# Issuing seven input loads from GpSimd's queue, gated on a vector-engine semaphore, in place of SyncE's queue

### What does this kernel compute?

```python
pos = (adj > 0).astype(x.dtype)
neg = (adj < 0).astype(x.dtype)
node_support = concatenate([pos @ x, neg @ x], axis=1)
node_output = node_support @ node_weight + node_bias
edge_output = (adj @ x) @ edge_weight + edge_bias
out = layernorm(x + relu(node_output) + edge_output)      # x: 8192 x 128, adj: 8192 x 8192
```

### What was edited?

The seven loads of `x_stage` are taken out of SyncE's order. GpSimd, which before only set three constants, issues them after those: each waits until VectorE has split the unit three ahead of the piece's first use (`lo_ready`), and from the third on until the buffer's last piece has been split (`x_lo_ready`). SyncE keeps the three head pieces of `x`, in the same places as before, and every load of `adj`.

```diff
+X_LEAD = 3
 ...
         @block.sync
         def _(sp):
             def load_x(n):
-                if n < X_HEAD:
-                    sp.dma_start(x_raw(n), x[:, slice(*x_pieces[n])]).then_inc(x_head_loaded[n], 16)
-                    return
-                if n - X_HEAD >= X_RING:
-
-                    sp.wait_ge(x_lo_ready, n - X_RING + 1)
-                sp.dma_start(x_raw(n), x[:, slice(*x_pieces[n])]).then_inc(x_loaded[(n - X_HEAD) % X_RING], 16)
+                sp.dma_start(x_raw(n), x[:, slice(*x_pieces[n])]).then_inc(x_head_loaded[n], 16)
 ...
-                if g + 2 < ALL:
-                    for n in range(x_needed(g + 1, TILES) if g else x_needed(0, TILES), x_needed(g + 2, TILES)):
+                if g == 0:
+                    for n in range(x_needed(0, TILES), X_HEAD):
                         load_x(n)
 ...
         @block.gpsimd
         def _(pool):
 ...
             pool.memset(ones_row[:], 1.0).then_inc(constants_set, 1)
+            for n in range(X_HEAD, len(x_pieces)):
+
+                pool.wait_ge(lo_ready, through(x_first[n][0] - X_LEAD))
+                if n - X_HEAD >= X_RING:
+
+                    pool.wait_ge(x_lo_ready, n - X_RING + 1)
+                pool.dma_start(x_raw(n), x[:, slice(*x_pieces[n])]).then_inc(x_loaded[(n - X_HEAD) % X_RING], 16)
```

### Where does the old version spend its time?

How to read it: one execution, slowest core, us unless ns; L and a number is a source line. 1 busy time by engine, 2 the same in 40 slices (tenths; PEclk the granted TensorE clock), 3 DMA queues, 4 the chain that set the end, 5 groups by cost and what they waited for, 6 DMA issues and landing times.

```text
span 168.7 us, 1898 instructions; the slowest of 8 cores (166.1 to 168.7 us)
## 1 busy us (share of the span) xinstructions
PE 157.8 (94%) x700; PEld 128.0 (76%) x700; DVE 133.0 (79%) x129; ACT 132.9 (79%) x121; POOL 0.5 (0%) x7
## 2 busy tenths in 40 slices
PE   7379999999999999999999999999999999999970
PEld 2057688888888888888888888888889888888860
DVE  1083999997999799999789988888778979982344
ACT  4071999998999898999799999889889099995020
POOL 1000000000000000000000000000000000000000
PEclk9956999999999999999999999999999999999996
DMA  3899999899389989889999878675767707100002
GB/s 22 121 335 290 349 364 317 278 336 348 150 320 322 290 294 338 295 228 279 341 306 297 291 262 262 251 260 225 249 249 251 245 4 251 64 0 0 0 0 72
DMA packets 7919, 38.62 MB, mean 229 GB/s; under 512 B 866, under 2 KB 1764, under 8 KB 4452
## 3 DMA queue, kind: packets, MB, share of 16 engines
q1 hardware_dynamic: 7904, 38.47, 70.6%
q10 hardware_dynamic: 4, 0.00, 0.0%
HBM read 37.95 MB, written 0.52 MB: 228 GB/s over the span
## 4 chain that ended last, share of the span: by engine, by line
PE 86%; DMA 6%; SPq 3%; DVE 2%; ACT 1%; issue 1%; DVEq 0%
PE edge_ps L548 17%; PE edge_ps L550 17%; PE edge_ps L549 17%; PE mask_ps L537 16%; PE mask_ps L538 16%; DMA raw<-adj 6%; SPq L263 3%; PE edge_out_ps L556 1%; PE node_out_ps L556 1%; DVE adj_lo L401 1%; SPq L242 1%; ACT adj_hi L328 1%; PE mask_ps L556 0%; DVE normed L455 0%; DVE summed L436 0%
## 5 line engine op out<-in xcount | busy, mean ns | idle before, releaser
L401 DVE TENSOR_TENSOR adj_lo<-raw,adj_hi 128x2048 fp32r<-128x2048 f32 (+2 forms) x39 | 74.4, 1906 | 5.3 <-ACT adj_hi L328 4.9
L328 ACT ACTIVATE adj_hi<-raw 128x2048 fp32r<-128x2048 f32 (+2 forms) x39 | 62.4, 1606 | 16.3 <-DMA raw<-adj 13.4
L319 ACT ACTIVATE relu_out<-raw 128x2048 bf16<-128x2048 f32 x32 | 60.7, 1897 | 0.0
L537 PE MATMUL mask_ps<-mask,x_hi 128*128 128x512 f32 x128 | 50.8, 397 | 4.1 <-DVE mask L394 4.1
L394 DVE TENSOR_SCALAR mask<-raw 128x2048 fp32r<-128x2048 f32 (+2 forms) x39 | 40.3, 1032 | 16.6 <-DMA raw<-adj 8.6
L548 PE MATMUL edge_ps<-adj_hi,x_hi 128*128 128x512 f32 (+1 forms) x132 | 51.5, 390 | 0.4 <-DVE adj_lo L401 0.4
L549 PE MATMUL edge_ps<-adj_lo,x_hi 128*128 128x512 f32 (+1 forms) x132 | 51.0, 386 | 0.0
L550 PE MATMUL edge_ps<-adj_hi,x_lo 128*128 128x512 f32 (+1 forms) x132 | 51.0, 386 | 0.0
L538 PE MATMUL mask_ps<-mask,x_lo 128*128 128x512 f32 x128 | 50.5, 395 | 0.0
L537 PEld LDWEIGHTS mask_ps<-mask,x_hi 128*128 128x128 f32 x128 | 24.4, 191 | 9.8 <-issue 4.8
L548 PEld LDWEIGHTS edge_ps<-adj_hi,x_hi 128*128 128x128 f32 x132 | 25.2, 191 | 6.1 <-DVE adj_lo L401 1.2
(11 more groups left out here) (36 smaller groups left out, 28.9 us busy)
## 6 DMA issues: line engine op xcount, KB each, us to landing
raw<-adj SPq DMA_DIRECT2D x27, 1024.0 KB, 6.8
raw<-adj SPq DMA_DIRECT2D x8, 512.0 KB, 12.0
x_stage<-x SPq DMA_DIRECT2D x7, 512.0 KB, 8.9
raw<-adj SPq DMA_DIRECT2D x4, 256.0 KB, 8.2
x_own<-x SPq DMA_DIRECT2D x1, 256.0 KB, 7.1
out<-normed SPq DMA_DIRECT2D x1, 256.0 KB, 2.0
out<-normed SPq DMA_DIRECT2D x2, 128.0 KB, 1.7
x_own<-x SPq DMA_DIRECT2D x1, 192.0 KB, 8.0
```

The costliest lines, as they stand in the source:

```text
L319: act.activation(relu_out[:, g % 2], raw[:, g % RAW_RING], ACT.Relu, scale=NEG_SCALE, accum_out=neg_sums[:, g:g + 1]).then_inc(negatives_a ...
L328: act.activation(adj_hi[:, g % SPLIT_RING, span], raw[:, g % RAW_RING, span], ACT.Copy).then_inc(hi_ready, 1)
L401: dve.tensor_tensor(adj_lo[:, g % SPLIT_RING, span], raw[:, g % RAW_RING, span], adj_hi[:, g % SPLIT_RING, span].bitcast(F32), ALU.subtrac ...
L537: pe.matmul(into[:], x_tile(x_hi, u, t), mask_unit[:, cols(t, t + 1)], start=first, stop=False)
```

### How fast was the old version?

| | before |
|---|---|
| time, median of 3 runs (lowest to highest) | 170.66 us (170.48 to 172.27) |
| the profiled execution's own time | 170.53 us |
| its span on the slowest core | 168.7 us |
| PE busy | 157.8 us (94%) x700 |
| DVE busy | 133.0 us (79%) x129 |
| ACT busy | 132.9 us (79%) x121 |
| POOL busy | 0.5 us x7 |
| the chain that ended last | PE 86%; DMA 6%; SPq 3%; DVE 2%; ACT 1%; issue 1% |

### What happened to the run time?

Run time went up by 4.5%.

The changed kernel takes 179.34 us (median of 4 runs, 177.9 to 180.66) beside 170.88 us before on the same chip: a ratio of 1.0449, 95% interval 1.0378 to 1.0519. It is 4.5% slower. Every core grew longer, by different amounts: 166.1 to 168.7 us before, 169.8 to 178.8 us after (profiled executions). In some executions the cores of one die run longer than those of the other; the ratios leave these out, and the profiled execution of the changed kernel, 180.66 us, is one of them.

What follows compares the result with a forecast made beforehand. The prediction took TensorE to bound the kernel. It priced the freer SyncE queue at 0 and a first-piece stall at 0 to 0.5 us: 170.66 + 0.2 = 170.9 us, range 170.0 to 173.4.

Steps and rivals of the forecast that it cites:

- TensorE bounds the kernel: From about 18.5 us to the tail TensorE streams a unit every 4.54 us, after its last wait for data.
- a freer SyncE queue: Seven issues of some 0.4 us and 1.5 us of waiting leave SyncE's queue; no TensorE wait hangs on them: 0.
- The first piece must land within 6.5 us of its release: Before units 4 and 5 are rounded: landing needed by about 26.7 us, estimated 5 to 7 us, stall 0 to 0.5 us.
- The room: At unit 5: remainder done at 35.7 us before the change, wanted by TensorE at 37.7 us, leaving 2.0 us.
- The rival named: First piece needs 8.9 us, lands at 29.1 us, stalls TensorE 2.4 us: 173.1 us; slower by over 1%: 0.32.
- The fall of the clock: On top of the 173.1 us: more time if the idle engine's clock falls as after 8 us; no size given.
- the other pieces have more room: Second piece, released near 35.7 us, is rounded at 41.4 us with some 2.8 us to spare; later ones still more.

### Why was the prediction wrong?

The forecast was 170.9 us, in effect no change; the kernel came out 4.5% slower. The main cause is the moment of release: in the changed kernel VectorE's split of the unit three ahead comes only about 4.8 us before ScalarE is ready for the piece, and the piece needs about 8 us (up to 9.2) to land. ScalarE, which works in order, waits 2.3 to 4.4 us for five of the seven pieces on the slowest core; VectorE waits for ScalarE, and TensorE runs dry. Released one unit sooner, from the same queue, the kernel took 171.19 us, 1.0028 (0.9987 to 1.0069) of the time before. Released three units ahead but from SyncE's queue it took 181.71 us. So the new queue is not the main cause.

Point by point:

- TensorE bounds the kernel, and nothing is to be gained from a freer SyncE queue, priced at 0. This held: with the pieces on GpSimd and four units of lead, SyncE is as free of them as in the change, and the time is that of before within 0.7%.
- The first piece must land within 6.5 us of its release at 20.2 us, and was estimated at 5 to 7 us. This term was mis-sized: on the slowest core it took 29.3 - 20.1 = 9.2 us. The row of the same 512 KB in SyncE's queue, 8.9 us, was at hand and was set aside as the cost of standing in line. Moving the issue to a queue of its own did not shorten it: in the 2 us from 22 to 24 us the engines moved 0.41 MB for SyncE's queue and nothing for GpSimd's, and the piece's data flowed only from 24 us on. The room was also a little smaller than 2.0 us: unit 4's first half comes ahead of unit 5, and before, its remainder was done at 30.63 us and wanted at 31.35 + 4 x 0.227 = 32.26 us, 1.6 us later.
- The rival named was this first piece at 8.9 us, 2.4 us of stall, 173.1 us. For that piece it was right: TensorE waited 1.33 + 0.91 us at unit 4, where the piece is first used. As a time it was too small, because it counted one piece. With only the first piece late the kernel lost 0.9% (2.1% by the median of all executions); with only the first piece early, and the six others late, it lost 4.3%. The fall of the clock that it named as an addition did not cause the 4.5%: on the slowest core the clock granted after 20 us is 1.00 (the upper of its two levels, 2.4 GHz), and of the eight cores only core 3 had a lower granted clock after 20 us, 0.76 from 31 to 38 us.
- That the other pieces have more room is the step that failed: the second was given 2.8 us to spare, the later ones more. The 2.8 us are in the trace of before: unit 8's remainder is done at 46.16 + 2.29 = 48.45 us and wanted at 49.48 + 8 x 0.227 = 51.30 us. But with a release at 35.7 us and the rounding at 41.37 us they let the piece land 8.5 us after its release, less than the 8.9 us of SyncE's row; in the changed kernel it took 9.0 us. And the room was read in a kernel without such waits and treated as available every time, while it is a stock that comes back slowly. ScalarE needs about 3.70 us for a unit (starts of 35.95, 39.65 and 43.34 us in the changed kernel's trace) and TensorE 4.54 us, so the stock grows by 0.84 us a unit, 3.4 us in four, less 0.95 us for rounding the piece itself: 2.4 us. The waits for the first three pieces, four units apart, were 4.07, 4.27 and 4.42 us; what is more than the stock TensorE pays, at each of them.

These are the rows of the kernel before (rounding of the second piece, remainders of units 8 and 9, start of unit 8 on TensorE):

```profile
41.37 1.05 ACT L313 ACTIVATE x_hi<-x_stage 128x1024 fp32r<-128x1024 f32 x1
...
46.16 2.29 DVE L401 TENSOR_TENSOR adj_lo<-raw,adj_hi 128x2048 fp32r<-128x2048 f32 x1
...
49.48 0.39 PE L537 MATMUL mask_ps<-mask,x_hi 128*128 128x512 f32 x1
...
49.86 2.29 DVE L401 TENSOR_TENSOR adj_lo<-raw,adj_hi 128x2048 fp32r<-128x2048 f32 x1 [0.27 <-ACT adj_hi L328]
```

The whole can be read as a loop, and in this form could have been worked out from the trace of before. The release waits for VectorE's split, the split waits for ScalarE's rounding, and that stands behind the last piece. Before, VectorE ended the split of unit 9, which releases the third piece in the change, at 49.86 + 2.29 = 52.15 us, 10.8 us after the second piece's rounding began; with 8.9 us to land, that is an estimate of 19.7 us for four units. In the changed kernel the second piece's rounding starts at 49.52 us, the third's release follows 11.1 us later (60.60) and its landing 9.2 us after that (69.81): 20.3 us, where TensorE needs 4 x 4.54 = 18.2 us. So four units cost 2.1 us more than they should, the first two times, and TensorE's four-unit steps to units 16 and 20, 19.4 and 19.1 us, about 1 us each. With one unit more of lead the release comes 3.7 us sooner in the loop, 20.3 - 3.7 = 16.6 us, which is below TensorE's 18.2 us, and TensorE paces the kernel again. The run with four units of lead shows it: 43.29 - 26.61 = 16.7 us from the first piece's rounding to the second's on its slowest core, with ScalarE ahead of TensorE.

That the queue makes little difference fits what the Trainium skill's page "Trainium Kernel Development and Optimization", section "Key Constraints", says: loads issued from different engines run on the same 16 DMA engines and interleave. The runs agree: in GpSimd's queue the piece took 8.0 us in the median and in SyncE's, released as late or later, 8.1 us.

### What carries over to other kernels?

When a load is tied to an event instead of a place in an order, measure two times in the trace: from that event to the first engine that wants the data, not to the engine that bounds the kernel, and from issue to landing under the kernel's own traffic. If the second is longer, follow the loop from landing to next release; if its period exceeds that of the bounding engine, the loss recurs in every round, and spare work ahead hides only a part of it. A lead of one more unit, 3.7 us here, was the difference between 4.5% and nothing. More was not better: five units instead of four took 1.0106 of the time before, for a reason that was not tried by itself.

### What did the hardware show that was not expected?

A load in a queue of its own did not start at once. These are the transfers by queue (packets, MB, share of the 16 engines' time) in the 2 us from 22, from 24 and from 26 us in the changed kernel, whose first piece was released at 20.12 us (q1 is SyncE's queue, q0 GpSimd's):

```profile
q1 hardware_dynamic: 111, 0.41, 95.8%
...
q1 hardware_dynamic: 122, 0.42, 67.9%
q0 software_dynamic: 42, 0.17, 30.0%
...
q1 hardware_dynamic: 82, 0.48, 57.1%
q0 software_dynamic: 91, 0.34, 43.8%
```

Some 4 us passed before a packet of the piece moved, of which GpSimd's issuing instruction covers 1.01 us; once it moved, the two queues shared the engines. In half-microsecond stretches of this core's trace the second, third and fifth pieces, too, moved their first packet 4 to 4.5 us after their release. The sixth began 1.5 us after its release, when SyncE's queue had run empty, and the seventh 1.0 us after. Full engines alone are not the reason: in the first 1 us after the fifth piece's release at 82.12 us SyncE's queue took 15% and then 12% of them. The fourth piece, released at 68.01 us, landed in 5.2 us, and the sixth, released at 89.93 us, in 4.8 us, the shortest on this core. The Trainium skill's page "DMA: Bandwidth & Descriptors", section "Anatomy of one DMA — SWDGE (gpsimd) path", fits 2.0 us plus the bytes at 436 GB/s for such a load, an estimate of 3.2 us for 512 KB; no piece of the cores' traces of the changed kernel took less than 3.8 us, and under this kernel's traffic the median is 8.0 us. What holds the first packet back stays open.
